# Turning only the four blocks of the state: a graph network of five steps on one core

## The diff under test

Only the four blocks L11, L12, L22 and L21 of each half of the state are turned: 8 turns per step where there were 14. The sums S1 to S4 are then formed by VectorE alone, from the turned blocks in the banks and from copies of some of them that ScalarE parks in the scratch area; GpSimd forms no sums of the state any more. In steps 2 to 4 four of the turns stand among the products of the step's last set, two behind the second gate of the fourth chunk, and two among the next step's first products. The order of the products in the second half of the sets becomes P1, P2, P5, P6, P3, P7, P4 (it was P1, P5, P6, P3, P7, P2, P4). The splits, sums and the state's own split are written between the parts of the gates on VectorE. The output head's weights are turned and scaled in the last chunk but one (they were in the last). In the part before the gates, the positions of some transposes, parks and sums in the program order are moved (not shown), and GpSimd's building of one operand is cut into finer pieces.

```diff
--- before.py
+++ after.py
@@ -53,13 +53,15 @@
 G = len(GATES)
 RZ_BANKS = [(6, 7), (4, 5)]
 
-TURNS = [(0, L11), (0, L12), (0, L22), (0, S1), (0, S3), (0, S2), (0, S4),
-         (1, L12), (1, L22), (1, L11), (1, S1), (1, S3), (1, S2), (1, S4)]
-TURN_BANKS = [0, 1, 2, 3, 0, 1, 2, 3, 0, 4, 5, 4, 5, 4]
-NT = len(TURNS)
-COMBS = [S1, S3, S2, S4]
-
-TURN_AT = {(2, 0): (0, 1), (2, 1): (2, 3), (2, 2): (4, 5), (2, 3): (6,), (3, 1): (7, 8)}
+BASES = [(0, L11), (0, L12), (0, L22), (0, L21), (1, L12), (1, L22), (1, L11), (1, L21)]
+BASE_BANKS = [0, 1, 2, 4, 3, 0, 4, 5]
+NB = len(BASES)
+
+LEFTS = [(0, L11), (0, L12), (0, L22), (0, S1), (0, S2), (0, S3), (0, S4),
+         (1, L12), (1, L22), (1, L11), (1, S1), (1, S2), (1, S3), (1, S4)]
+NT = len(LEFTS)
+COMB_SLOT = {S1: 0, S2: 1, S3: 3, S4: 2}
+COMBS = [S1, S2, S3, S4]
 
 
...
             build((T3, T2, T4))
-            combine_state(0)
             for t in range(1, STEPS):
                 for p in range(2):
                     for d in range(2):
                         add_c22(set_no(t, p, d))
                     if t == 1 and p == 0:
+
+                        pool.wait_ge(gate_on, G * CHUNKS + 2)
                         build((T1,))
-                if t < STEPS - 1:
-                    combine_state(t)
...
+            def copy_base(t, i):
+
+                h, piece = BASES[i]
+                act.wait_ge(turned, NB * t + i + 1)
+                if i == 3:
+                    if t >= 1:
+                        act.wait_ge(c22_added, set_no(t, 1, 1) + 1)
+                else:
+                    act.wait_ge(left_split, NT * t + 7)
+                slot = {L21: 3, L22: 0, L12: 2}[piece]
+                nc.scalar.activation(scratch[:, slot, :], bank[BASE_BANKS[i]], ACT.Copy).then_inc(base_copied, 1)
...
+                h, piece = LEFTS[i]
+                if piece in COMBS:
+                    act.wait_ge(comb_dve, 8 * t + 4 * h + COMBS.index(piece) + 1)
+                else:
+                    act.wait_ge(turned, NB * t + BASES.index((h, piece)) + 1)
+                    if h == 0 and t >= 1:
+
+                        kind = {L11: "P1", L12: "P2", L22: "P4"}[piece]
+                        act.wait_ge(done[kind], set_no(t, 1, 1) + 1)
+                    if h == 0 and piece == L22:
+
+                        act.wait_ge(comb_dve, 8 * t + 1)
+                nc.scalar.activation(Lp[:, HI, piece, 4 * h:4 * h + 4, :], left_source(i), ACT.Copy,
...
+            def finish_left(t):
+                split_left(t, 9)
+                copy_base(t, 7)
+                for i in range(10, NT):
+                    split_left(t, i)
...
@@ -783,17 +839,19 @@
                 for d in range(2):
                     keep_p1(t, 1, d)
                     keep_p5(t, 1, d)
+                    split_uv(t, 1, d, C11)
+                    if d == 1 and t < STEPS - 1:
+                        split_left(t, 0)
+                        split_left(t, 1)
                     keep_u2(t, 1, d)
                     split_uv(t, 1, d, C12)
                     keep_u3(t, 1, d)
                     split_uv(t, 1, d, C22)
-                    split_uv(t, 1, d, C11)
                     split_uv(t, 1, d, C21)
...
+            def combine_left(t, h, piece):
+                base = 8 * t + 4 * h
+                block = {k: bank[BASE_BANKS[BASES.index((h, k))]] for k in (L11, L12, L22, L21)}
+                if piece == S1:
+
+                    dve.wait_ge(base_copied, 4 * t + (1 if h == 0 else 4))
+                    dve.wait_ge(turned, NB * t + (3 if h == 0 else 8))
+                    if h == 0:
+                        if t >= 1:
+                            for c in (C11, C12, C22):
+                                dve.wait_ge(uv_split[c], set_no(t, 1, 1) + 1)
+                        ins = nc.vector.tensor_tensor(scratch[:, 0, :], block[L22], scratch[:, 3, :], ALU.add)
+                    else:
+                        dve.wait_ge(left_split, NT * t + 7)
+                        ins = nc.vector.tensor_tensor(scratch[:, 0, :], block[L21], scratch[:, 0, :], ALU.add)
+                elif piece == S2:
+                    dve.wait_ge(comb_dve, base + 1)
+                    ins = nc.vector.tensor_tensor(scratch[:, 1, :], scratch[:, 0, :], block[L11], ALU.subtract)
+                elif piece == S3:
+
+                    dve.wait_ge(base_copied, 4 * t + (1 if h == 0 else 4))
+                    dve.wait_ge(comb_dve, base + 1)
+                    ins = nc.vector.tensor_tensor(scratch[:, 3, :], block[L11], scratch[:, 3, :], ALU.subtract)
+                else:
+                    dve.wait_ge(comb_dve, base + 2)
+                    if h == 0:
+                        ins = nc.vector.tensor_tensor(scratch[:, 2, :], block[L12], scratch[:, 1, :], ALU.subtract)
+                    else:
+                        dve.wait_ge(base_copied, 4 * t + 3)
+                        ins = nc.vector.tensor_tensor(scratch[:, 2, :], scratch[:, 2, :], scratch[:, 1, :], ALU.subtract)
+                ins.then_inc(comb_dve, 1)
+
+            def finish_left(t):
+                split_left(t, 9)
+                combine_left(t, 1, S1)
+                combine_left(t, 1, S2)
+                split_left(t, 10)
+                combine_left(t, 1, S3)
+                split_left(t, 11)
+                combine_left(t, 1, S4)
+                split_left(t, 12)
+                split_left(t, 13)
 
...
+                if first_half and t >= 1:
+                    combine_left(t, 0, S1)
+                add_degrees(K, 0)
+                if first_half and t >= 1:
+                    combine_left(t, 0, S2)
+                reset_state(K, 0)
+                if first_half and t >= 1:
+                    split_left(t, 2)
+                elif K == HEADS_AT:
+                    max_heads()
+                split_rs(K, 0)
+                if final:
+                    split_final(0)
+                add_degrees(K, 1)
+                if first_half:
+                    if t == 0:
+                        split_left(t, 0)
                     else:
-                        keep_part(K, n - 2)
-                    if t < STEPS - 1:
-                        for i in TURN_AT.get((pos, n), ()):
-                            split_left(t, i)
...
+                    if t == 0:
+                        split_left(t, 1)
+                        combine_left(t, 0, S1)
+                    else:
+                        combine_left(t, 0, S3)
+                split_rs(K, 1)
                 if final:
-                    split_heads()
+                    split_final(1)
+                add_degrees(K, 2)
+                if first_half:
+                    if t == 0:
+                        split_left(t, 2)
+                        combine_left(t, 0, S2)
+                    else:
+                        combine_left(t, 0, S4)
+                elif second_half:
+                    split_left(t, 7)
+                keep_part(K, 0)
+                if first_half:
+                    if t == 0:
+                        split_left(t, 3)
+                        combine_left(t, 0, S3)
+                    else:
+                        split_left(t, 4)
+                add_degrees(K, 3)
+                if first_half:
+                    if t == 0:
+                        combine_left(t, 0, S4)
+                        split_left(t, 4)
+                    else:
+                        split_left(t, 5)
+                elif second_half:
+                    split_left(t, 8)
+                elif K == HEADS_AT:
+                    scale_heads()
+                keep_part(K, 1)
+                if final:
                     split_final(2)
+                    add_degrees(K, 4)
                 else:
-                    split_state(K + 1)
-                for f in range(FT):
-                    add_degrees(K, 4 + f)
-                    update(K, f)
-
-            build(4)
+                    split_state(K + 1, 0)
+                    if K == HEADS_AT:
+                        split_state(K + 1, 1)
+                        split_heads()
+                    add_degrees(K, 4)
+                    if K != HEADS_AT:
+                        split_state(K + 1, 1)
+                update(K, 0)
+                add_degrees(K, 5)
+                if first_half:
+                    if t == 0:
+                        split_left(t, 5)
+                    split_left(t, 6)
+                update(K, 1)
...
@@ -1571,6 +1712,9 @@
                         pe.wait_ge(left_split, NT * t)
                     else:
                         pe.wait_ge(state_new, FT * (K - 1) + m + 1)
+                    if pos == 2 and m == 0 and t < STEPS - 1:
+
+                        pe.wait_ge(base_copied, 4 * t + 1)
...
             def turn_left(t, i):
-                h, piece = TURNS[i]
-                b = bank[TURN_BANKS[i]]
...
-                if i < 4:
+                h, piece = BASES[i]
+                b = bank[BASE_BANKS[i]]
...
```

(95 more changed lines are left out.)

153 lines of the change are left out of this document (72 added, 81 removed).

## What the kernel has to compute

```python
state = prop_state
for _ in range(N_STEPS):                      # 5
    s_in = state @ in_W.T + in_b
    s_out = state @ out_W.T + out_b
    a_in = Af @ s_in                          # Af: 2048 x 2048, entries 0 and 1
    a_out = AfT @ s_out
    a = jnp.concatenate([a_in, a_out, state], axis=-1)
    r = jax.nn.sigmoid(a @ r_W.T + r_b)
    z = jax.nn.sigmoid(a @ z_W.T + z_b)
    joined = jnp.concatenate([a_in, a_out, r * state], axis=-1)
    h_hat = jnp.tanh(joined @ h_W.T + h_b)
    state = (1.0 - z) * state + z * h_hat
out = jnp.tanh(state @ o1_W.T + o1_b) @ o2_W.T + o2_b
```

## The kernel as it stood

| | before |
|---|---|
| median time | 1118.94 us (3 runs, 1117.74 to 1118.99) |
| the profiled execution's own time | 1118.05 us |
| its span | 1116.3 us |
| TensorE (PE) busy | 1091.2 us, 98% |
| VectorE (DVE) busy | 656.4 us, 59% |
| ScalarE (ACT) busy | 372.5 us, 33% |
| GpSimd (POOL) busy | 137.7 us, 12% |
| mean granted TensorE clock | 0.987 of full speed |

### Its profile

The page is one execution under the profiler, slowest core; times in us unless marked ns, Lnnn a source line. Parts: engine busy times, 40 slices in busy tenths (PEclk is TensorE's granted clock), DMA queues, the critical chain, the costliest instruction groups (busy, mean ns, idle before and its releaser), DMA issues.

```text
span 1116.3 us, 13448 instructions
## 1 busy us (share of the span) xinstructions
PE 1091.2 (98%) x5575; PEld 549.5 (49%) x5575; DVE 656.4 (59%) x972; ACT 372.5 (33%) x560; POOL 137.7 (12%) x107
## 2 busy tenths in 40 slices
PE   8998989999999999999999999999999999999997
PEld 7653444455434445454444545444454544444466
DVE  6669977977567417733742673374267337426787
ACT  4947323233223223322322332232233323222454
POOL 1219280200040011000000100000010000003000
PEclk9899999999999999999999999999999999999998
DMA  9820000000000000000000000000000000003002
GB/s 342 328 113 1 1 1 1 1 1 1 1 1 1 1 1 1 1 1 1 1 1 1 1 1 1 1 1 1 1 1 1 1 1 1 1 1 119 1 0 77
DMA packets 9396, 27.99 MB, mean 25 GB/s; under 512 B 748, under 2 KB 4472, under 8 KB 7288
## 3 DMA queue, kind: packets, MB, share of 16 engines
q1 hardware_dynamic: 9336, 27.14, 6.7%
HBM read 25.04 MB, written 2.10 MB: 24 GB/s over the span
## 4 chain that ended last, share of the span: by engine, by line
PE 86%; DVE 8%; ACT 3%; SPq 1%; DMA 1%; issue 1%; POOL 0%; DVEq 0%
PE psum L1549 36%; PE psum L1531 34%; PE psum L1445 8%; PE psum L1631 2%; ACT work L548 1%; DVE psum L1108 1%; DVE psum L1107 1%; DMA work<-adj_dram 1%; PE psum L1772 1%; PE psum L1399 1%; PE psum L1665 1%; ACT psum L628 1%; PE psum L1431 1%; DVE work L1097 1%; DVE state_t L1126 1%
## 5 line engine op out<-in xcount | busy, mean ns | idle before, releaser
L1549 PE MATMUL psum<-work,W 128*128 128x512 f16 x2160 | 474.3, 380 | 5.3 <-DVE work L1097 3.0
L1549 PEld LDWEIGHTS psum<-work,W 128*128 128x128 f16 x2160 | 212.2, 98 | 257.8 <-issue 6.8
L1531 PE MATMUL psum<-Xv,Lp 128*128 128x512 fp8e4 x896 | 197.3, 379 | 0.0
L1531 PE MATMUL psum<-Xu,Lp 128*128 128x512 fp8e4 x896 | 196.0, 379 | 0.0
L1531 PEld LDWEIGHTS psum<-Xu,Lp 128*128 128x128 f16 x896 | 87.7, 98 | 104.9
L1531 PEld LDWEIGHTS psum<-Xv,Lp 128*128 128x128 f16 x896 | 87.8, 98 | 103.0
L628 ACT ACTIVATE psum<-psum,biases,inv 128x512 f32<-128x512 f32 x80 | 60.0, 750 | 232.5 <-DVE psum L1108 232.5
L452 POOL TENSOR_TENSOR work<-work 128x512 f32<-128x512 f32 x16 | 20.8, 1301 | 740.6 <-ACT work L574 740.6
L1107 DVE SCALAR_TENSOR_TENSOR psum<-work,c_gate,psum 128x512 f32<-128x512 f16 x120 | 89.7, 748 | 21.8 <-PE psum L1549 21.8
L1108 DVE SCALAR_TENSOR_TENSOR psum<-work,c_gate,psum 128x512 f32<-128x512 f16 x120 | 90.7, 756 | 4.2
L1080 DVE TENSOR_TENSOR work<-psum,work 128x512 f32<-128x512 f32 x16 | 11.1, 692 | 135.1 <-PE psum L1531 135.1
(11 more groups left out here) (178 smaller groups left out, 940.1 us busy)
## 6 DMA issues: line engine op xcount, KB each, us to landing
work<-adj_dram SPq DMA_DIRECT2D x16, 1024.0 KB, 7.5
Xv<-x_dram SPq DMA_DIRECT2D x8, 256.0 KB, 7.3
Xv<-x_dram SPq DMA_DIRECT2D x4, 512.0 KB, 8.2
out_dram<-Xv SPq DMA_DIRECT2D x8, 256.0 KB, 2.0
Xu<-L_gnn_r_W_dram SPq DMA_DIRECT2D x1, 768.0 KB, 7.1
Xu<-L_gnn_z_W_dram SPq DMA_DIRECT2D x1, 768.0 KB, 8.5
Xu<-L_gnn_h_W_dram SPq DMA_DIRECT2D x1, 768.0 KB, 10.0
Xv<-L_gnn_o_W_dram SPq DMA_DIRECT2D x2, 256.0 KB, 3.3
```

Of the source, the lines that this page charges most:

```text
L1531: last = mm(bank[SET_BANKS[d][b]], Lp[:, part, piece, i, :], moving(d, p, right, i), start=(fresh and i == 0 and part == HI), stop=(i == H ...
L1549: last = mm(b, W16[:, wp, q, k, m * P:(m + 1) * P], src, start=(first and i == 0 and j == 0), stop=(final and i == len(kts) - 1 and j == 2))
```

## Forecast, written ahead of the run

The prediction took TensorE, busy 1091.2 of 1116.3 us, to bound the kernel. Its terms summed as 1118.9 - 11.3 - 2 + 7 + 0.5 = about 1113 us, 8 times in 10 between 1106 and 1119.

## Timing with the edit

Faster: a run takes 1.4% less time than it did.

The kernel after takes 1104.56 us (median of 4 runs, 1102.37 to 1105.81) against 1118.97 us, a ratio of 0.9864 (95% interval 0.9836 to 0.9893): 14.4 us or 1.4% faster. The forecast was 1113 us, 1106 to 1119.

A forecast was written before the change was run, and what follows sets the result against it.

The forecast's parts named there:

- the part before the gates: Work ahead of the first gate: predicted no change, give or take 2 us.
- the opening sentence: Whole kernel: TensorE bounds it, busy 1091.2 of 1116.3 us; within the steps only its own order holds it up.
- The turns: TensorE, four steps: 14 turns per step become 8, 96 of 224 transposes go at 0.12 us each, 11.3 us saved.
- The copies laid bare: Second half of sets: P4 right after P7 waits for ScalarE's copy, 0.8 to 0.9 us, 8 times, 7 us added.
- late state blocks: At the step's seam: VectorE gains about 16 sums of 0.70 us from GpSimd; 0.5 us added.
- The head weights: Last chunk: earlier turning removes most of a 1.9 us wait and shortens VectorE's last chunk, about 2 us saved.
- the way to the other side: Third chunk: VectorE's gaps fill, TensorE waits 2 to 3 us per step, giving 1122 us; slower by over 0.2%: 0.09.

## Review

### Why the prediction was wrong

Faster was right, the size was not: 14.4 us where 6 were forecast.

**The step that failed is the one that gave the part before the gates "no change, give or take 2 us", together with the opening sentence that within the steps nothing but TensorE's order holds it up.** For GpSimd's finer pieces the sum had no term at all. TensorE is busy 98% of the span, but the other 2% held waits that had nothing to do with the turns, and the change moved work that bore on them. These are the three longest waits of TensorE in the kernel before (us in total, times, longest): at the end of the first chunk of gates, in the second step's gates, and among the first sums:

```profile
PE psum L1549 <- DVE work L1097: 3.0, 1, 3.0
...
PE psum L1549 <- DVE work L1073: 2.3, 1, 2.3
...
PE psum L1445 <- ACT Xu L554: 2.2, 1, 2.2
```

The moves that bear on them were put into the kernel before by themselves, all 14 turns kept: GpSimd's building of sums of adjacency blocks in instructions half as long, the last of it started later; ScalarE's parks (copies of first sums out of their banks), the last transposes and a split of the weights written earlier; the product of the largest degree written later; VectorE's own building spread otherwise. The kernel went from 1119.2 to 1107.2 us: 12.0 of the 14.4 us. That is the main cause of the outcome. In the trace of that run they are 5.0 us before the first gate (0.6 of them a start that differs from execution to execution), 3.2 us in the first two chunks and 4.1 us in the second step's first gates.

Two mechanisms make up most of them. First, GpSimd's long instructions hold VectorE up, inside the gates and not before them. An addition on VectorE of two operands in SBUF took 1.21 us alone and up to 3.02 us beside GpSimd instructions of 2.0 to 3.0 us (kernel before; shortest, median and longest in ns):

```profile
L1037 DVE TENSOR_TENSOR Xu<-Xu x8: 1211/1218/3022, 140.4 to 321.2; 128x1024 fp8e4<-128x1024 fp8e4 x8
```

```profile
L422 POOL TENSOR_TENSOR Xv<-Xv x4: 1998/2716/2987, 315.8 to 323.1; 128x1024 fp8e4<-128x1024 fp8e4 x4
```

The sum that a gate of the second step needed came late, TensorE stood 2.3 us and then ran near its lower clock level (granted 0.55 over 3.1 us), 4.1 us in all. A similar delay, of VectorE's split of the state, cost 3.0 us of wait at the end of the first chunk. Cutting GpSimd's instructions into halves alone, nothing else changed, gave 6.35 us (1112.8 us), the largest part that was measured by itself; its trace has 2.6 us of them in the first two chunks and 4.1 us in the second step's first gates. GpSimd's later start alone gave 2.5 us. With the halves kept, starting GpSimd as early as before in the kernel after cost nothing (1103.3 us against 1104.6). The Trainium skill says on the page "SBUF — State Buffer", section "Who interferes with whom", that VectorE and GpSimd share one pair of ports, which is an exclusive lock, and that a VectorE instruction with two SBUF inputs contends with a GpSimd instruction that reads SBUF. The trace agrees: with the halves the longest such addition took 2.28 us, 1.07 us more than alone, about one of GpSimd's shorter instructions (1.09 us at least), while the degree terms, one input in SBUF and one in PSUM, stayed at 0.74 to 0.76 us beside them.

```profile
L1037 DVE TENSOR_TENSOR Xu<-Xu x8: 1212/1218/2279, 142.0 to 318.3; 128x1024 fp8e4<-128x1024 fp8e4 x8
```

Second, the first gate hangs on a chain that starts on VectorE: the column sums, 20 us later the largest degree, and 35 us of TensorE's own products behind that the first gate. With the last transposes and VectorE's last split of the weights moved forward and the degree product four matmuls later, the sums began 3.7 us earlier and the first gate came 4.3 us earlier in the trace; the kernel took 1116.1 us, 3.4 us less. The transposes alone took 1115.9 us, 3.2 us less, but in their trace the sums began only 0.6 us earlier and the first gate no earlier; where they gain stays open. Writing the parks earlier alone gave nothing (1120.4 us): TensorE's wait of 2.2 us at the park only moved to the degree, where the wait grew from 1.35 to 4.9 us. A wait that stands ahead of a later wait for the same chain cost nothing here. The two parts measured alone add up to 9.6 to 9.8 us of the 12.0; the intervals of each (about 2 us either way) cover the rest, and what the spread of VectorE's own building gave was not run by itself.

**The turns** were sized rightly: 96 transposes fewer at 0.12 us, 11.3 us. Putting 96 back into the kernel after cost 10.9 us (1115.5 us).

**The copies laid bare** were sized rightly as well. In the new order the product P4 adds into its bank right behind P7, and TensorE stands while ScalarE copies the sum between them out: 7 us forecast; eight waits of 0.78 us, with some 0.16 us lost behind each, are 7.5 us in the trace. Writing other work between P7 and P4 gave 9.0 us; the 1.5 us more lie within the uncertainty. So turns and copies together gave -3.6 us by the stages, where the terms of the forecast add up to -3.8 with half a microsecond for late state blocks, of which no wait shows.

**The head weights**, turned one chunk earlier, were not worth the 2 us forecast. TensorE waited 1.9 us for their largest value in the last chunk before, and 2.0 us for their scale in the last but one after, where a wait for the last state also grew from 0.3 to 1.9 us; with them put back, the kernel took 1104.9 us, the same as after. The stage from there to the end is 0.6 us longer after.

**VectorE**, feared as the way to the other side, did not fall behind: the kernel after shows no wait of TensorE on a split or sum of the state in steps 2 to 4.

### What to carry to other kernels

When one engine is 98% busy, list its waits and the clock behind each of them before calling the rest fixed; a few waits of 2 to 3 us, some with a slower stretch behind them, were worth as much here as 96 instructions removed (12.0 and 10.9 us). Ask for each wait which chain ends there, and move the start of that chain: relieving an earlier wait on the same chain, as the parks did, gained nothing. Where TensorE waits for VectorE's work on two SBUF operands and GpSimd works beside it, try shorter GpSimd instructions: halving them alone gave 6.35 us. When products add into one bank with copies between, keep other work between a product and the next on its bank: doing so made the kernel after another 9.0 us faster (1095.5 us), and with three moves near the end it came to 1092.6 us.

### What the hardware showed that was not expected

The clock behind a wait of 2.2 us is not the same in every execution: in the kernel before, the stretch from 92 to 96 us behind such a wait had a granted clock of 0.63; in the run with GpSimd's later start the same wait of 2.2 us was followed by 1.00. It cost nothing either way, since the degree was waited for behind it: 1.35 us there in the first, 2.9 us in the second.

```profile
92.00:96.00 4.00, 2.78 (x7) 1.04 (x8) 4.00 (x5) 4.00 (x8) 4.00 (x1) 0.63 0.00 0
```

```profile
92.00:96.00 4.00, 3.51 (x17) 1.63 (x18) 4.00 (x4) 4.00 (x8) 4.00 (x1) 1.00 0.00 0
```

The wait of 2.27 us in the second step's gates had two prices as well. Behind it the granted clock was 0.55 over 3.1 us in the kernel before, and the stage took 50.75 us; in the two runs with the parks alone and with the transposes, split and degree product, the same wait was followed by 1.00, and the stage took 49.06 us. Without the wait it took 46.62 us, so that the same wait cost 4.1 or 2.4 us. That may be why its removal by GpSimd's later start gave 2.5 us; no run separates the two.
